# Softmax reciprocals of an attention block through a small table, offset products split, first and last stages reordered

**Profiler page.** The page is one execution under the profiler, slowest core; times in us unless marked ns, Lnnn a source line. Parts: engine busy times, 40 slices in busy tenths (PEclk is TensorE's granted clock), DMA queues, the critical chain, the costliest instruction groups (busy, mean ns, idle before and its releaser), DMA issues.

```text
span 2010.2 us, 28935 instructions
## 1 busy us (share of the span) xinstructions
PE 1987.8 (99%) x10016; PEld 1694.7 (84%) x10016; DVE 1688.6 (84%) x2261; ACT 999.1 (50%) x1522; POOL 292.3 (15%) x321
## 2 busy tenths in 40 slices
PE   8999999999999999999999999999999999999998
PEld 6788888888888888888888888888888888888886
DVE  6698797988979788797987979889797887979877
ACT  6464454644545455454644546445454554546442
POOL 2020110302102020020201103021020200203001
PEclk8999999999999999999999999999999999999999
DMA  5332324234051431415224242340514314152221
GB/s 199 145 138 94 132 90 177 94 131 151 31 198 73 164 128 37 183 73 198 94 94 133 86 178 93 135 155 23 198 73 161 131 42 177 74 198 94 96 83 63
DMA packets 61339, 242.07 MB, mean 120 GB/s; under 512 B 3456, under 2 KB 5504, under 8 KB 53120
## 3 DMA queue, kind: packets, MB, share of 16 engines
q1 hardware_dynamic: 61184, 241.71, 32.6%
q0 software_dynamic: 128, 0.01, 0.0%
HBM read 200.81 MB, written 40.89 MB: 120 GB/s over the span
## 4 chain that ended last, share of the span: by engine, by line
PE 57%; DVE 24%; issue 9%; ACT 6%; DMA 1%; DVEq 1%; SPq 1%; ACTq 0%
PE ps L369 19%; PE ps L370 19%; PE ps L371 19%; DVE tot L953 5%; DVE acc L1033 4%; DVE h_lo L327 3%; DVE pt_lo L1040 3%; DVE st L1022 3%; DVE ob L964 2%; ACT xs_b L316 1%; ACT st L796 1%; DVE xs_b L964 1%; DVE v_lo L1059 1%; DVE xs_b L348 1%; DVE res L335 1%
## 5 line engine op out<-in xcount | busy, mean ns | idle before, releaser
L369 PE MATMUL ps<-pt_hi,v_hi 128*128 128x512 f32 x1024 | 400.1, 391 | 3.6 <-DVE pt_lo L1040 3.6
L370 PE MATMUL ps<-pt_lo,v_hi 128*128 128x512 f32 x1024 | 399.8, 390 | 0.0
L371 PE MATMUL ps<-pt_hi,v_lo 128*128 128x512 f32 x1024 | 399.5, 390 | 0.0
L369 PE MATMUL ps<-g_hi,h_hi 128*128 128x512 f32 x896 | 348.8, 389 | 1.6 <-ACT ps L741 1.6
L370 PE MATMUL ps<-g_lo,h_hi 128*128 128x512 f32 x896 | 348.7, 389 | 0.0
L371 PE MATMUL ps<-g_hi,h_lo 128*128 128x512 f32 x896 | 348.7, 389 | 0.0
L369 PE MATMUL ps<-pv_hi,h_hi 128*128 128x256 f32 x896 | 256.2, 286 | 0.3 <-DMA pv_lo<-pv_keep 0.3
L370 PE MATMUL ps<-pv_lo,h_hi 128*128 128x256 f32 x896 | 253.8, 283 | 0.0
L371 PE MATMUL ps<-pv_hi,h_lo 128*128 128x256 f32 x896 | 253.7, 283 | 0.0
L1213 POOL PARTITION_ALL_REDUCE tot<-acc x32 | 70.3, 2198 | 1215.4 <-DVE acc L1016 1215.4
L369 PEld LDWEIGHTS ps<-pt_hi,v_hi 128*128 128x128 f32 x1024 | 193.0, 189 | 43.6 <-DVE pt_lo L1040 4.0
(11 more groups left out here) (137 smaller groups left out, 3464.6 us busy)
## 6 DMA issues: line engine op xcount, KB each, us to landing
res<-in_x SPq DMA_DIRECT2D x31, 1024.0 KB, 5.5
pv_hi<-pv_keep SPq DMA_DIRECT2D x16, 1792.0 KB, 7.3
pv_lo<-pv_keep SPq DMA_DIRECT2D x16, 1792.0 KB, 11.2
wm_hi<-wm_keep SPq DMA_DIRECT2D x15, 1792.0 KB, 7.5
wm_lo<-wm_keep SPq DMA_DIRECT2D x15, 1792.0 KB, 11.4
xs_b<-in_x SPq DMA_DIRECT2D x17, 1024.0 KB, 5.0
xs_a<-in_x SPq DMA_DIRECT2D x16, 1024.0 KB, 4.9
ob<-in_x SPq DMA_DIRECT2D x15, 1024.0 KB, 7.0
```

Source lines behind the costliest of these rows:

```text
L369: nc.tensor.matmul(ps[:, bank, cs], lh, rh, start=first, stop=False, skip_group_check=seeded)
L370: nc.tensor.matmul(ps[:, bank, cs], lh, rl, start=False, stop=False, skip_group_check=seeded)
L371: return nc.tensor.matmul(ps[:, bank, cs], ll, rh, start=False, stop=last, skip_group_check=seeded)
```

**Timings so far.**

- median of three runs: 2008.77 us (2005.69 to 2011.57)
- profiled execution, its own time: 2012.0 us
- its span: 2010.2 us
- TensorE busy: 1987.8 us (99%)
- VectorE busy: 1688.6 us (84%)
- ScalarE busy: 999.1 us (50%)
- GpSimd busy: 292.3 us (15%)
- reciprocal, line 953, 32 of 128x512: 107.1 us, 3347 ns each
- load of 1 MB into xs_a, 16 of them, issue to landing: 4.9 us median

**Reference program.**

```python
B, C, H, W = (16, 512, 32, 32)          # GROUPS = 32, N = H * W
h = _group_norm(x, gn_w, gn_b)
qkv = jnp.einsum('bchw,oc->bohw', h, qkv_w) + qkv_b[None, :, None, None]
q, k, v = jnp.split(qkv, 3, axis=1)     # each reshaped to (B, N, C)
attn = jax.nn.softmax(jnp.einsum('bnc,bmc->bnm', q, k) * scale, axis=-1)
h = jnp.einsum('bnm,bmc->bnc', attn, v)
h = jnp.einsum('bchw,oc->bohw', h, proj_w) + proj_b[None, :, None, None]
return x + h
```

**Change tried.** The sums of a chunk no longer go through a reciprocal of 128x512. SyncE copies one row of 512 sums into a 128x4 tile, VectorE takes the reciprocal of that, and two more transfers write it to HBM and read it back into all partitions. In the middle batches the second chunk's reciprocal moves ahead of the rest of the next batch's normalized input, right behind the first chunk's division. Each offset product is split in two halves; the first goes ahead of and between the two matmuls for the group statistics, the second behind the first two G products. Around them the setup on ScalarE and VectorE is reordered. In the first batch the last four operands of V are finished behind the first two score sums, and the high operands are stored through GpSimd's queue. In the last batch the second chunk runs over the first four of its tiles of positions for all four output tiles, then over the other four.

```diff
...
         def h_hi_half(act, b, p):
-            act.wait_ge(h_full, at(b, CT, CT))
+            act.wait_ge(h_full, at(b, CT, 2 if p == P1 else CT))
             if p in (P5, P7, P6, P3):
...
         RAW, WS_HI, WS_LO = (raw0, raw1), (ws0_hi, ws1_hi), (ws0_lo, ws1_lo)
-        U_BANK, O_BANK, NORM_BANK = 2, 6, 7
+        U_BANK, O_BANK, NORM_BANK = 6, 4, 7
         POOL_TILES = 2
...
                 for j in range(CT):
+                    if pair == 1 and t == 0 and j == U_BANK - CT:
+                        pe.wait_ge(vec_out, 1)
                     if pair == 1 and t == 0 and j == NORM_BANK - CT:
...
                         mm.then_inc(wp_mm, 1)
-        def vector_product(pe, w, vec, bank):
-            for j in range(CT):
+        def vector_product(pe, w, vec, bank, js):
...
+            for j in js:
                 for t in range(CT):
...
                                           vec[:, t:t + 1], start=(t == 0), stop=(t == CT - 1))
-            mm.then_inc(vec_mm, 1)
+            if CT - 1 in js:
+                mm.then_inc(vec_mm, 1)
         def weight_hi(act, pair, t):
...
             weight_product(pe, 0)
+            pe.wait_ge(small_in, 4 * 16)
+            vector_product(pe, raw0, bq, U_BANK, (0, 1))
             pe.wait_ge(consts, 4)
             group_mean_mm(pe, 0, NORM_BANK)
+            vector_product(pe, raw0, bq, U_BANK, (2, 3))
             group_var_mm(pe, 0, NORM_BANK)
             weight_product(pe, 1)
-            pe.wait_ge(small_in, 4 * 16)
             pe.wait_ge(wm_lod, 7)
-            vector_product(pe, raw0, bq, U_BANK)
         def act_setup(act):
...
                 nc.scalar.activation(wm_hi[:, p, :, :], src, ACT.Copy).then_inc(wm_hid, 1)
-            for j in range(CT):
-                normalize(act, 0, j)
+            normalize(act, 0, 0)
+            normalize(act, 0, 1)
             act.wait_ge(wp_mm, CT)
             h_hi_half(act, 0, P1)
-            h_hi_half(act, 0, P5)
+            normalize(act, 0, 2)
+            normalize(act, 0, 3)
             act.wait_ge(wp_mm, 2 * CT)
             act.wait_ge(wm_lod, 7)
-            for k in range(2):
-                nc.scalar.activation(pk_raw[k], PV_FROM[k], ACT.Copy).then_inc(pv_raw, 1)
+            nc.scalar.activation(pk_raw[0], PV_FROM[0], ACT.Copy).then_inc(pv_raw, 1)
+            h_hi_half(act, 0, P5)
+            nc.scalar.activation(pk_raw[1], PV_FROM[1], ACT.Copy).then_inc(pv_raw, 1)
             for p in H_ORDER[2:]:
...
             rsqrt_seed(dve, 0, NORM_BANK)
+            dve.wait_ge(vec_mm, 1)
+            nc.vector.tensor_copy(gbias[:, :], ps[:, U_BANK, 0:CT]).then_inc(vec_out, 1)
+            dve.wait_ge(vec_out, 1)
+            nc.vector.tensor_tensor(tbias[:, :], gbias[:, 2:4], gbias[:, 0:2], ALU.subtract).then_inc(vec_out, 1)
             dve.wait_ge(wm_hid, 3)
...
                                         ALU.subtract).then_inc(wm_lod, 1)
+            h_lo_half(dve, 0, P1)
             h_sums(dve, 0)
-            h_lo_half(dve, 0, P1)
-            dve.wait_ge(vec_mm, 1)
-            nc.vector.tensor_copy(gbias[:, :], ps[:, U_BANK, 0:CT]).then_inc(vec_out, 1)
-            dve.wait_ge(vec_out, 1)
-            nc.vector.tensor_tensor(tbias[:, :], gbias[:, 2:4], gbias[:, 0:2], ALU.subtract).then_inc(vec_out, 1)
-            h_rest(dve, 0)
+            h_lo_half(dve, 0, P5)
+            h_s2(dve, 0)
+            h_lo_half(dve, 0, P2)
+            h_lo_half(dve, 0, P6)
             output_offset(dve)
+            h_lo_half(dve, 0, P4)
+            h_s4(dve, 0)
+            h_lo_half(dve, 0, P7)
+            h_lo_half(dve, 0, P3)
         def pe_batch(pe, b, nxt):
...
                     pe.wait_ge(o_ev, at(b, 2 * CT, O_EV[4 * s] - 2 * CT))
-                if p == P5 and first:
-                    pe.wait_ge(vec_out, 1 if s == 0 else 3)
+                if (s, p) == (1, P1) and first:
+                    pe.wait_ge(vec_out, 3)
+                if (s, p) == (1, P5) and first:
+                    pe.wait_ge(pv_raw, 2)
                 if p == P5 and not first:
...
             def outputs_by_tile():
-                for j in range(CT):
-                    js = slice(j * P, (j + 1) * P)
-                    bank_left(1, j)
-                    for m in range(NT):
-                        if j == 0:
-                            pe.wait_ge(p_lod, at(b, 2 * Q, Q + m // 2 + 1))
-                        mm = product(4 + j, (v_hi[:, m, js], v_lo[:, m, js]),
-                                     (pt_hi[:, m, :], pt_lo[:, m, 1, :]), m == 0, m == NT - 1)
-                    mm.then_inc(o_mm, NT // CT)
+                for half in range(2):
+                    for j in range(CT):
+                        js = slice(j * P, (j + 1) * P)
+                        if half == 0:
+                            bank_left(1, j)
+                        for m in range(half * NT // 2, (half + 1) * NT // 2):
+                            if j == 0:
+                                pe.wait_ge(p_lod, at(b, 2 * Q, Q + m // 2 + 1))
+                            mm = product(4 + j, (v_hi[:, m, js], v_lo[:, m, js]),
+                                         (pt_hi[:, m, :], pt_lo[:, m, 1, :]), m == 0, m == NT - 1)
+                        if half == 1:
+                            mm.then_inc(o_mm, NT // CT)
             for s, p in G_ORDER:
                 g_product(s, p)
+                if first and (s, p) == (0, P1):
+                    pe.wait_ge(pv_raw, 1)
+                    vector_product(pe, raw1, bv, O_BANK, (0, 1))
                 if first and (s, p) == (0, P5):
-                    pe.wait_ge(pv_raw, 2)
-                    vector_product(pe, raw1, bv, O_BANK)
+                    vector_product(pe, raw1, bv, O_BANK, (2, 3))
             for r in range(2):
...
             def inverted(ch):
-                dve.wait_ge(sum_all, at(b, 2, ch + 1))
-                nc.vector.reciprocal(tot[:, ch, :], tot[:, ch, :]).then_inc(inverse, 1)
...
+                dve.wait_ge(spread, at(b, 32, 16 * (ch + 1)))
+                nc.vector.reciprocal(few[:, ch, :], few[:, ch, :]).then_inc(few_inv, 1)
             def divided(ch, j):
...
                     dve.wait_ge(o_mm, at(b, 2 * NT, NT))
-                    dve.wait_ge(inverse, at(b, 2, 1))
+                    dve.wait_ge(inverse, at(b, 32, 16))
                 else:
                     dve.wait_ge(o_mm, at(b, 2 * NT, 0))
-                    dve.wait_ge(inverse, at(b, 2, 0))
+                    dve.wait_ge(inverse, at(b, 32, 0))
                     dve.wait_ge(h_lod, at(b, HN, HN))
...
                 dve.wait_ge(pv_sum, 4)
-                for k, p in enumerate(PV_ORDER):
...
+            def values_lower(dve, ks):
+                for k in ks:
+                    p = PV_ORDER[k]
                     dve.wait_ge(pv_hid, k + 1)
...
                 values_operands(dve)
-            running_max(0, 0, 1)
+                values_lower(dve, range(0, 3))
+            if before is not None:
+                running_max(0, 0, 1)
             s_c22(0, 0)
             s_c22(0, 1)
+            if before is None:
+                values_lower(dve, range(3, 7))
+                running_max(0, 0, 1)
             s_c21(0, 0)
...
                     divided(0, j)
+            inverted(1)
+            if nxt is not None:
                 h_rest(dve, nxt)
-            inverted(1)
-            if nxt is None:
+            else:
                 last_outputs(0)
...
                     pool.wait_ge(pv_kept, PV_KEPT)
+                    pool.wait_ge(pv_kept_hi, PV_KEPT)
                 pool.wait_ge(maxed, at(b, 14, 11 if ch == 0 else 14))
...
                 nc.gpsimd.partition_all_reduce(tot[:, ch, :], acc[:, ch, :], P, RADD).then_inc(sum_all, 1)
+            if before is None:
+                for k, p in enumerate(PV_ORDER):
+                    pool.wait_ge(pv_hid, k + 1)
+                    pool.dma_start(quarter(pv_keep[0][:, p * C:(p + 1) * C]), pk_hi[p]).then_inc(pv_kept_hi, 16)
             max_over_partitions(0)
...
             sum_over_partitions(1)
...
+        def sums_inverted(sp, b, ch):
+            sp.wait_ge(sum_all, at(b, 2, ch + 1))
+            sp.dma_start(few[:, ch, :], tot[0:1, ch, :].rearrange("o (p k) -> o p k", p=P)).then_inc(spread, 16)
+            sp.wait_ge(few_inv, at(b, 2, ch + 1))
+            sp.dma_start(sums_way[ch].rearrange("(p k) -> p k", p=P), few[:, ch, :]).then_inc(few_out, 16)
+            sp.wait_ge(few_out, at(b, 32, 16 * (ch + 1)))
+            sp.dma_start(tot[:, ch, :], sums_way[ch].partition_broadcast(P)).then_inc(inverse, 16)
         def sp_batch(sp, b, nxt, before):
...
                     sp.wait_ge(pv_lod, k + 1)
-                    for keep, w in zip(pv_keep, (pk_hi, pk_lo)):
-                        sp.dma_start(quarter(keep[:, p * C:(p + 1) * C]), w[p]).then_inc(pv_kept, 16)
+                    sp.dma_start(quarter(pv_keep[1][:, p * C:(p + 1) * C]), pk_lo[p]).then_inc(pv_kept, 16)
                 sp.wait_ge(pv_kept, PV_KEPT)
```

(5 more changed lines are left out.)

**Predicted.** TensorE was taken as 99% busy, so only its idle time could be won in middle batches and most gain lay at the ends. Start 5, end 6.5 and boundaries 4 sum to 15.5 us: 1994 us, range 1987 to 2002.

**Outcome.** Run time went down by 0.99%.

The kernel takes 1990.01 us after the change (median, 1987.43 to 1991.01) against 2009.11 us before: the ratio is 0.9901, with a 95% interval of 0.9888 to 0.9913. That is 19.1 us faster; the interval spans 17.5 to 22.5 us. The forecast was 1994 us within 1987 to 2002.

The account below looks back on a forecast made before the run.

Parts of the forecast that it names:

- The borders: Batch boundaries: fifteen TensorE waits, 4.4 us in all, should vanish with both reciprocals (6.7 us a batch) off VectorE: 4 us.
- the premise that what can be won lies mostly at the two ends: Whole kernel: TensorE is 99% busy, so middle batches offer only its idle time; gains lie mostly at start and end.
- The last chunk: End of last batch: 48 matmuls ahead and a tiny reciprocal remove a 3.6 us wait and 3.4 us clock loss: 6.5 us.
- The start: First batch, around the two offset products: splitting the first into TensorE's waits and less half-speed work save 5 us.
- The first term: Start: the first offset product's halves run in TensorE's 1.2 and 1.6 us waits for group statistics, saving some 2.8 us.
- The second term: Start: perhaps 2 us of half-speed work behind the first offset product saved as well.
- The way to slower: Boundaries: chained table transfers at 4.9 us each delay the division over 1 us at 15 boundaries, some 18 us; slower 0.04.

**Why the forecast of 1994 us held, and where its steps missed.**

**The main cause.** About half of the gain of 19.1 us comes from the fifteen borders between batches, where the G stage (the merged weights times the normalized input, 84 matmuls) begins. The second chunk's divisions on VectorE used to begin 4.61 us behind the first G matmul. A sum on VectorE stood behind them, ScalarE waited for that sum (4.21 us at the last border), and the copy that TensorE needs stood behind that on ScalarE; so TensorE stood still once a batch. The G stage took 19.7 us in place of the 19.04 that 84 matmuls at 0.2267 us take: 10.0 us in 15 batches. With the reciprocal table alone on the kernel before, G is 19.04 us in every one of these batches, and the kernel takes 1997.3 us against 2009.7; 4.1 us of what that run gained lie in the last chunk.

**The borders were forecast at 4 us and brought 10.0.** This is the term that was mis-sized, and with it the premise that what can be won lies mostly at the two ends: the borders were the largest of the three gains. The 4.4 us in the list of waits were taken for their cost. A matmul is shown 0.39 us long while its successor starts 0.23 us behind it, so a wait that the list gives as 0.20 us was 0.59 us from start to start, 0.36 over the normal 0.227, and the next start came 0.10 us late as well; smaller delays of 0.01 to 0.06 us ahead of it are in no list. The Trainium skill says of this, in "Perfetto Trace Analysis", section "Summary: the profiler window per engine type", that a TensorE record runs from the start of the prefetch to an estimated end; the trace agrees, with 0.39 us records 0.227 us apart.

**One of the two reciprocals was enough for the borders.** The forecast counted on the 6.7 us a batch of both. The divisions came only 4.3 us earlier, since 2.1 us went into a sum that now runs beside GpSimd's all-reduce, and little of that was needed: with the table for the first chunk alone they came 1.1 us earlier, with the second chunk's table alone 3.2 us, and G was 19.04 us both times. The gain is a threshold and doesn't go with the VectorE time given back. The new place of the second reciprocal does not explain the gain: with 128x512 reciprocals in the new place and no table the 15 G stages took 302.9 us in place of 295.6 (20.18 us each), since ScalarE's last high half of the input then comes 3.2 us later and stands ahead of the copy that TensorE waits for. That kernel, with the rest of the change in it, took 2007.95 us. A small reciprocal in the old place was not run, so what the place is worth with the table stays open.

**The last chunk was forecast at 6.5 us and brought 6.6,** by the mechanism named: the wait of 3.6 us behind VectorE's wide reciprocal and the half clock behind it are both gone. But the two remedies overlap. The new order with wide reciprocals brings the whole 6.6 us; the table with the old order brings 4.1, and TensorE then still waits 1.9 us, because the subtraction that it needs is stretched from 2.29 to 4.37 us beside the all-reduce.

**The start was forecast at 5 us; it brought 5.3 in the profiles of the kernels before and after, and that is luck in part.** The start varies from run to run, so it is read from all profiles that have the whole old start (four) or the whole new one (three). V first starts at 106.6, 103.1, 106.5 and 105.2 us with the old start and at 101.3, 100.0 and 100.1 with the new one, on average 4.9 us earlier. The parts of this, on average:

| us | first G matmul at | length of the first G stage | length of the first S stage |
|---|---|---|---|
| old start | 38.85 | 26.26 | 40.23 |
| new start | 35.86 | 26.27 | 38.32 |
| gained | 2.99 | -0.01 | 1.91 |

The first term, 2.8 us for the first offset product beside the group statistics, held: 3.0 on average (4.3 from the profile before to the one after, where the weight products ahead of G end at 35.2 us both times). The second term, 2 us of half-speed work behind the products, was not gained: the first G stage, in which it lies, is as long as before. In these two profiles the granted clock over 40 to 60 us is 0.76 in the window where it was 0.80, and 17 matmuls start 0.42 to 0.6 us behind their predecessors there before, 15 after, in place of 0.23. In its place came 1.9 us that were not foreseen: the first S stage lost a wait of 1.6 us, since ScalarE's high halves of V's operands no longer stand ahead of the score copies. With that part put back the S stage took 40.21 us in place of 38.31 (one run).

**The way to slower did not come.** The three transfers of a table took 2.0, 1.4 and 4.2 us from issue to landing, not 4.9 each:

```profile
tot<-sums_way SPq DMA_DIRECT2D x32, 256.0 KB, 4.2
...
few<-tot SPq DMA_DIRECT2D x32, 2.0 KB, 2.0
sums_way<-few SPq DMA_DIRECT2D x32, 2.0 KB, 1.4
```

At the last border the read-back is issued at 1856.23 us; 4.2 us later is 1860.4, and the division that needs it begins at 1863.61. The price given for it was too high as well: two transfers of 4.9 us against 9 us of work are 0.8 us late, 12 us at 15 borders and not 18, and even a division 3.5 us behind the first G matmul cost TensorE nothing (it is 0.35 us behind it after the change).

The sum was 5 + 6.5 + 4 = 15.5 us; the stages gained 5.3, 6.6 and 10.0 from the one profile to the other, and the timed medians differ by 19.1. The time, 4 us under the forecast, lies in the range although the border term was off by 6 us: the miss was on the good side and the range wide enough, and the start's size held only because one gain took the place of another.

**What to carry to other kernels.**

A small wait that returns at each border of a loop is priced by the distance between the starts of the matmuls on its two sides, or by the length of the stage, and not by the idle time in a list. Where such a wait is under a microsecond, ask first how much lead would remove it; any cheap microsecond on the engine that is late may do; here 1.1 us of lead brought the same 10.0 us as 4.3. Before an instruction is moved forward in an in-order engine, look at what the other engines wait for among those that it now stands ahead of.

**What the runs showed of the hardware that was not expected.**

- Two operations of VectorE with two SBUF operands were stretched beside GpSimd's all-reduce: the sum of the input's quarters took 3.26 us in place of 1.21 (medians of 16 batches), and two subtractions in the last chunk 4.37 in place of 2.29. The 128x512 reciprocal, with one operand, took 3.35 us beside the same all-reduce and 3.35 without it, so in the kernel before it kept the sum away from the all-reduce. The other side pays as well: the all-reduce takes 4.08 us beside the sum and 3.23 beside the reciprocal.

```profile
1858.50 3.23 POOL L1218 PARTITION_ALL_REDUCE tot<-acc  x1 [5.90 <-DVE acc L1033]
```

```profile
1843.70 4.08 POOL L1253 PARTITION_ALL_REDUCE tot<-acc  x1 [5.90 <-DVE acc L1061]
```

  The first line is of the kernel before, the second of the kernel after. The Trainium skill, "GPSIMD Engine Reference", section "Specifications", says that GpSimd shares its SBUF interfaces with VectorE and contends with its instructions that have two SBUF inputs; the trace agrees, with 2.05 us lost by the sum.
- In the last chunk of the kernel before, a distance of 3.97 us between two starts was followed by 12 matmuls with starts 0.42 to 0.43 us apart (1.2 GHz of the two levels, against 0.227 us at 2.4 GHz; the granted clock is 0.57 from 1984 to 1991 us). Distances of 0.84 and 1.91 us, in the run with the last chunk tile by tile and the small table, were followed by none (granted clock 1.00 from 1964 to 1971 us).
